# Attention over 512 short sequences: keys and queries projected for four tiles at once, and another order of work at the start and the end

## The chip, the cores and the metric

The kernel runs on the 8 cores of one Trainium2 chip. Every core takes 64 of the 512 sequences and works alone; nothing is exchanged between cores. The metric is the time on the device of the slowest core, in microseconds (us). The cores start together and share the chip's memory (HBM).

## The reference

For each sequence `x` (64 tokens of 128 values) and each of 8 heads of width 32:

```python
Q = jnp.einsum('bnd,hdk->bhnk', x, W_Q)
K = jnp.einsum('bnd,hdk->bhnk', x, W_K)
V = jnp.einsum('bnd,hdk->bhnk', x, W_V)
scores = jnp.einsum('bhnk,bhmk->bhnm', Q, K) * SCALE
attn = jax.nn.softmax(scores, axis=-1)
ctx = jnp.einsum('bhnm,bhmk->bhnk', attn, V)
ctx = ctx.transpose(0, 2, 1, 3).reshape(x.shape[0], x.shape[1], H * ATT)
res = x @ W_res
return jax.nn.relu(ctx + res)
```

All in float32, with B, N, D = 512, 64, 128 and H * ATT = 256.

## The kernel before

A core holds 4096 tokens: 32 tiles of 128 tokens (two sequences each), taken as 16 pairs of tiles (a pair is 256 tokens). `LAST` is 15, the last pair. `x` comes in transposed, in five loads.

Projections are made exact enough with three products each (`three_products`, L277): inputs and weights are split into a rounded part (`_hi`) and the rest (`_lo`), and lo*hi + hi*lo + hi*hi are summed in PSUM. The rounding of `x` is done by ScalarE (pairs 0 to 3) and VectorE (the later ones, L621), the rest by GpSimd (`rest_x`, L228; pair 0 by VectorE).

For one pair TensorE (PE) does this: `project_keys` and `project_queries` (two chunks of 128 weight columns each, times three products, with 256 tokens as the moving side: 12 matmuls of 128x256), the scores in two halves (`first_scores`, `second_scores`, L321, small fp32 matmuls on 32 rows and 64 columns of the array), `project_vr` (values and residual, 6 matmuls of 128x512), and, five steps later, `attend` (L381: attention weights times values, 32 fp32 matmuls of 32 queries each, which the trace shows as 64 records, since an fp32 matmul is two instructions, each with a weight load of its own).

VectorE (DVE) takes for each pair: `maxima` (L558), `shift` (L567 or L573), a transpose of 32x32 blocks (L582), the rounding of a later pair, and of the pair five steps back the reciprocal of the sums and the scaling (`context`, L587 and L593). ScalarE (ACT) copies keys and queries (L442, L446), values (L463, four copies) and residual (L465) out of PSUM, does the exponential (L474), and the final relu (`finish`, L489). The turned attention weights are moved by 16 DMAs of 64 KB for two pairs (`move_blocks`, L169; 10 issued by SyncE, 6 by GpSimd). GpSimd adds the residual (L251). SyncE stores four tiles (512 KB) at a time (`store`, L175), and at the end two, one, and one.

The order is written out by hand. PE at step s: for s below 5, scores of s, keys and queries of s+1, values of s-1. From 5 on: `attend(s-5)`, first half of the scores, keys of s+1, second half, queries of s+1, values of s-1. The last two pairs have no DMA transposition: PE turns them (`transpose`, L364), and ScalarE writes the exponentials straight to where `attend` reads them (L480). Step 15: attend 10, first scores, values of 14, attend 11, second scores, values of 15, transpose 14. After it: attend 12, transpose 15, attend 13, 14, 15. The last pair is finished in halves (L601, L606, L616, L494), and ScalarE issues the last store (L533).

`keep_busy` (L391) gives PE matmuls of zeros that nobody reads: 8 before the first projection, 2 and 2 around the first queries, 3 and 3 around those of pair 1.

PSUM is four areas of two banks: keys and queries (`kq_banks`), scores, values and residual (`vr_banks`), context. Each is held once, so each is freed by the copy out of it before the next use.

Of the kernel before, what the change touches and what calls it, by code (L numbers as in the profile page):

```python
# [7 lines left out]
def build_attention_program(nc: bass.Bass, x_t: bass.AP, w_t: bass.AP, out: bass.AP):  # L8

# [13 lines left out]
    F = out.shape[1]  # L23
    N, ATT = 64, 32
    H = F // ATT
    HP = H // 2
# [17 lines left out]
    V_RING, R_RING, C_RING, P_RING, O_RING = 4, 4, 4, 3, 3  # L44
# [4 lines left out]
    with ctx:  # L49
# [16 lines left out]
        qT = [sb(f"qT{i}", [128, CHUNKS, PAIR]) for i in range(2)]  # L66
        kT = [sb(f"kT{i}", [128, CHUNKS, PAIR]) for i in range(2)]
# [37 lines left out]
        queries_copied = sem("queries_copied")  # L105
        first_keys_copied = sem("first_keys_copied")
# [33 lines left out]

        def vr_psum(q):

            return (kq_banks if q == LAST - 1 else vr_banks)[:, :].rearrange("p (u n) -> p u n", u=2)
# [5 lines left out]
        def ctx_of(q):  # L149
            banks = {LAST - 2: vr_banks, LAST: kq_banks}.get(q, ctx_banks)  # L150
            return banks[:, :].rearrange("p (u n) -> p u n", u=2)[:, :, 0:H * (ATT + 1)].rearrange(
                "p u (h e) -> p u h e", h=H)

# [20 lines left out]
        def _(sp):  # L174
# [6 lines left out]
            def step(s):  # L181
# [3 lines left out]
                for q in CTX_PAIRS.get(s, []):  # L185
                    if q % 2 == 1 and q < LAST:
# [11 lines left out]
            store(TILES - 4, 2, finished, LAST)  # L198
# [3 lines left out]
            for i in range(O_RING):  # L202
                stores = len(range(i, groups, O_RING)) + (2 if (groups - 1) % O_RING == i else 0)
# [3 lines left out]
        def _(pool):  # L207
# [46 lines left out]
            def step(s):  # L254
# [6 lines left out]
                if s + 4 < PAIRS:  # L261
                    rest_x(s + 4)
# [4 lines left out]
            rest_x(2)  # L267
            split_vr_weights()
            set_zeros(v_blocks[2:])
            set_ones()  # L270
            rest_x(3)
# [4 lines left out]
        def _(pe):  # L276
# [10 lines left out]
            def project_keys(q):  # L287
# [3 lines left out]
                else:  # L291
                    pe.wait_ge(x_split, q)
                if q == 2:

                    pe.wait_ge(first_keys_copied, 1)
                    pe.wait_ge(queries_copied, 1)
                elif q > 2:
                    pe.wait_ge(queries_copied, q)
# [12 lines left out]

            def score_rows(q, i):

                for c in range(CHUNKS):
                    for u in range(2):
                        for b in range(TB):
                            for j in range(2):
                                g = 2 * j + i
                                rows = slice(ATT * g, ATT * g + ATT)
                                tok = slice(u * TILE + b * N, u * TILE + b * N + N)  # L320
                                last = nc.tensor.matmul(score[j][N * b:N * b + N, u, 2 * c + i, :],  # L321
                                                        qT[q % 2][rows, c, tok], kT[q % 2][rows, c, tok],
# [3 lines left out]
            def first_scores(q):  # L326
                pe.wait_ge(queries_copied, q + 1)
# [11 lines left out]
            def project_vr(q):  # L339
# [4 lines left out]
                elif q == LAST - 1:  # L344
                    pe.wait_ge(queries_copied, PAIRS)
# [22 lines left out]
            def attend(q):  # L368
# [5 lines left out]
                if q == LAST - 2:  # L374
                    pe.wait_ge(vr_copied, PAIRS)
                elif 1 <= q < LAST:
                    pe.wait_ge(scaled, q if q < LAST - 1 else q - 1)
                for u in range(2):
                    for hp in range(HP):
                        for n in range(QB):  # L380
# [295 lines left out]
```

## Time and profile before

| | |
|---|---|
| time, median of 3 runs | 109.71 us (109.55 to 110.16) |
| the profiled execution | 108.76 us |
| its span on the cores, first to last instruction | 106.3 to 107.0 us |
| PE busy | 96.0 us, 90% |
| DVE busy | 77.8 us, 73% |
| ACT busy | 77.5 us, 72% |
| POOL (GpSimd) busy | 58.2 us, 54% |
| granted PE clock, mean of the cores | 0.978 to 0.989 |
| DMA over the span | 14.50 MB, 135 GB/s |

The profile is that of core 3, one of the two slowest. Its span is 107.0 us; 1.8 us of the execution's 108.76 lie around it. A busy PE is not a PE at its peak, as a matmul's recorded duration overlaps that of the next; the distance between starts says what one costs in a stream.

### The profile page before, as it was taken

The page shows a single profiled execution, that of the slowest core. Times are in us where ns is not written, and L with a number is a line of the kernel's source. Part 1 is how long each engine was busy: PE and PEld are TensorE (multiplying, and loading weights), DVE is VectorE, ACT ScalarE, POOL GpSimd, SP SyncE. Part 2 cuts the span into 40 slices and gives each one's busy share as a digit, 9 for nine tenths or more (in the row PEclk, how much of TensorE's full clock was granted, in tenths as well). Part 3 has the DMA queues.
Part 4 walks back from the last instruction along what each step waited for, and adds up shares of the span by engine and source line. Part 5 has one row for each costly group of instructions (what it writes and reads, how often), then busy time and mean ns, then how long its engine had stood idle before and what let it go on. Part 6 is the DMA issues. An engine that isn't in the chain of part 4 may idle for free.

```text
span 107.0 us, 5320 instructions; the slowest of 8 cores (106.3 to 107.0 us)
## 1 busy us (share of the span) xinstructions
PE 96.0 (90%) x2370; PEld 77.6 (72%) x2370; DVE 77.8 (73%) x101; ACT 77.5 (72%) x151; POOL 58.2 (54%) x92
## 2 busy tenths in 40 slices
PE   5999999999999999999999999999999999977100
PEld 2367697887988887878797878787878878867000
DVE  1535998988986979797979797979696736654730
ACT  4130677898987797969696969696979759796310
POOL 7008976591396198609870897079504952244400
PEclk9999999999999999999999999999999999999985
DMA  1889800084065217453655273466436452714991
GB/s 37 232 156 195 348 18 6 25 234 131 8 189 165 54 29 198 136 176 84 193 143 164 91 198 109 136 152 167 139 80 227 127 169 75 198 35 137 208 214 39
DMA packets 10135, 14.50 MB, mean 135 GB/s; under 512 B 2080, under 2 KB 6688, under 8 KB 9984
## 3 DMA queue, kind: packets, MB, share of 16 engines
q1 hardware_dynamic: 8480, 11.15, 37.6%
q0 software_dynamic: 1344, 2.76, 9.9%
q8 instruction: 18, 0.29, 1.3%
q10 hardware_dynamic: 288, 0.26, 0.8%
q14 instruction: 5, 0.04, 0.2%
HBM read 2.62 MB, written 4.19 MB: 64 GB/s over the span
## 4 chain that ended last, share of the span: by engine, by line
PE 90%; issue 3%; DVE 2%; ACT 1%
PE kq_banks L284 26%; PE vr_banks L284 21%; PE score_banks L321 19%; PE ctx_banks L381 14%; PE ctx_banks L391 5%; PE kq_banks L381 1%; PE vr_banks L381 1%; PE score_banks L364 1%; PE kq_banks L364 1%; DVE context_sb L593 1%; ACT qT L446 1%; DVE context_sb L606 0%; DVE out_sb L616 0%; ACT out_sb L494 0%; DVE zeros L637 0%
## 5 line engine op out<-in xcount | busy, mean ns | idle before, releaser
L463 ACT ACTIVATE v_blocks<-vr_banks 64x256 f32<-64x256 f32 x60 | 23.0, 383 | 10.6 <-PE vr_banks L284 9.5
L558 DVE TENSOR_REDUCE row_max<-score_banks 128x16 f32<-128x1024 f32 x16 | 19.6, 1223 | 11.6 <-PE score_banks L321 11.6
L251 POOL TENSOR_TENSOR out_sb<-res_sb,context_sb 128x512 f32<-128x512 f32 x15 | 19.2, 1282 | 14.7 <-DVE context_sb L593 14.7
L234 POOL TENSOR_TENSOR x_lo<-x_in,x_hi 128x256 fp32r<-128x256 f32 x15 | 11.0, 736 | 22.9 <-DVE x_hi L621 17.6
L321 PE MATMUL score_banks<-kT,qT 32*64 32x64 f32 x1024 | 22.2, 223 | 0.7 <-ACT qT L446 0.2
L169 POOL DMA_DIRECT2D probs_t<-probs x42 | 20.9, 505 | 3.2 <-ACT probs L474 3.2
L321 PEld LDWEIGHTS score_banks<-kT,qT 32*64 32x64 f32 x1024 | 17.8, 132 | 5.9 <-ACT qT L446 2.0
L284 PE MATMUL kq_banks<-x_hi,w_lo 128*128 128x256 f32 x60 | 19.7, 328 | 0.0
L381 PEld LDWEIGHTS ctx_banks<-v_blocks,probs_t 128*32 128x32 f32 x896 | 13.7, 110 | 6.0 <-issue 5.9
L582 DVE STREAM_TRANSPOSE turned<-shifted 128x1024 f32<-128x1024 f32 x14 | 17.4, 1246 | 0.5
L567 DVE TENSOR_TENSOR shifted<-score_banks,row_max 128x1024 f32<-128x1024 f32 x14 | 17.1, 1225 | 0.5
L381 PE MATMUL ctx_banks<-v_blocks,probs_t 128*32 128x66 f32 x896 | 16.1, 222 | 1.3 <-DVE context_sb L593 1.3
L284 PE MATMUL kq_banks<-x_lo,w_hi 128*128 128x256 f32 x60 | 17.0, 283 | 0.0
L284 PE MATMUL kq_banks<-x_hi,w_hi 128*128 128x256 f32 x60 | 16.9, 281 | 0.0
L474 ACT ACTIVATE probs<-turned 128x1024 f32<-128x1024 f32 x14 | 14.7, 1049 | 0.7 <-DVE turned L582 0.7
L284 PEld LDWEIGHTS kq_banks<-x_hi,w_lo 128*128 128x128 f32 x60 | 11.3, 188 | 2.5 <-DVE w_lo L543 0.7
L284 PE MATMUL vr_banks<-w_lo,x_hi 128*128 128x512 f32 x30 | 12.0, 399 | 0.0
L284 PE MATMUL vr_banks<-w_hi,x_lo 128*128 128x512 f32 x30 | 11.8, 394 | 0.0
L284 PE MATMUL vr_banks<-w_hi,x_hi 128*128 128x512 f32 x30 | 11.7, 389 | 0.0
L284 PEld LDWEIGHTS kq_banks<-x_lo,w_hi 128*128 128x128 f32 x60 | 11.3, 189 | 0.1
L284 PEld LDWEIGHTS kq_banks<-x_hi,w_hi 128*128 128x128 f32 x60 | 11.3, 188 | 0.0
L446 ACT ACTIVATE qT<-kq_banks 128x512 f32<-128x512 f32 x15 | 9.0, 599 | 3.2 <-PE kq_banks L284 3.1
(61 smaller groups left out, 112.2 us busy)
## 6 DMA issues: line engine op xcount, KB each, us to landing
probs_t<-probs SPq DMA_DIRECT2D x70, 64.0 KB, 2.5
out<-out_sb SPq DMA_DIRECT2D x7, 512.0 KB, 4.2
probs_t<-probs POOLq DMA_DIRECT2D x42, 64.0 KB, 2.2
x_in<-x_t SPq DMA_DIRECT2D x1, 1024.0 KB, 11.8
x_in<-x_t SPq DMA_DIRECT2D x1, 512.0 KB, 9.1
w_in<-w_t SPq DMA_DIRECT2D x2, 128.0 KB, 3.1
x_in<-x_t SPq DMA_DIRECT2D x1, 256.0 KB, 4.9
w_in<-w_t SPq DMA_DIRECT2D x1, 256.0 KB, 7.0
```

The costliest lines, as they stand in the source:

```text
L169: eng.dma_start(probs_t[g % P_RING][to:to + BLOCK, n, :, :, :].rearrange("p u hp k -> p (u hp k)"), probs[g % 2][BLOCK * n:BLOCK * n + BLO ...
L234: nc.gpsimd.tensor_tensor(x_lo[:, c], x_in[:, c], x_hi[:, c].bitcast(fp32), ALU.subtract).then_inc(x_split, 1)
L251: nc.gpsimd.tensor_tensor(out_sb[i][:, u, :], res_sb[q % R_RING][:, :, :], context_sb[q % C_RING][:, :, :], ALU.add).then_inc(added, 1)
L284: last = nc.tensor.matmul(psum, stationary, moving, start=(n == 0), stop=(n == 2))
L321: last = nc.tensor.matmul(score[j][N * b:N * b + N, u, 2 * c + i, :], qT[q % 2][rows, c, tok], kT[q % 2][rows, c, tok], start=True, stop=True)
L381: last = nc.tensor.matmul(ctx_of(q)[BLOCK * n:BLOCK * n + BLOCK, u].rearrange("p (j hp) e -> p j hp e", j=2)[:, :, hp, :], probs_t[q // 2 ...
L446: nc.scalar.activation(qT[q % 2][:, :, :], query_psum(q), ACT.Copy).then_inc(queries_copied, 1)
L463: nc.scalar.activation(v_blocks[q % V_RING][64 * j:64 * j + 64, :, b, :, j, 0:ATT], v[:, :, j, :, :], ACT.Copy)
L474: nc.scalar.activation(probs[q // 2 % 2][:, :, u, :].rearrange("p c u k -> p c (u k)"), turned[q % 2][:, :, :], ACT.Exp, scale=SCALE).then ...
L558: nc.vector.tensor_reduce(out=row_max[q % 2][:, :], in_=score_banks[:, :].rearrange("p (h k) -> p h k", k=N), axis=AX.X, op=ALU.max).then_ ...
L567: last = nc.vector.tensor_tensor(shifted[q % 2][:, :].rearrange("p (kh h k) -> p h kh k", kh=2, h=2 * H), score_banks[:, :].rearrange("p ( ...
L582: nc.vector.transpose(turned[q % 2][:, :, :].rearrange("p c q -> p (c q)"), shifted[q % 2][:, :]).then_inc(turns_made, 1)
```

## The change

- Pairs 2 to 15 are taken as seven groups of two pairs. Keys and queries of a group are projected with 512 tokens as the moving side (`project_group`): keys in the even step, queries in the odd one, chunk 0 between the two halves of the scores and chunk 1 behind the second half (in steps 0 to 4 both behind). `qT` and `kT` hold two pairs each. ScalarE copies them with one instruction for four tiles. The first group (pairs 2 and 3) has its keys projected in step 0.
- `x` is prepared one pair earlier: ScalarE rounds pair 3 before it copies the keys of pair 1, GpSimd does `rest_x(3)` before the value weights, DVE and GpSimd take pairs 4 and 5 both in step 0.
- `keep_busy` is 4 before the first projection, 1 between keys and queries of pair 0, 1 behind the scores of pair 0, and none elsewhere (18 matmuls become 6).
- At the end: no projection of keys or queries in step 14, and values of 14 go there. In step 15: first scores, attend 10, values of 15, attend 11, second scores, transpose 14. The areas of PSUM that pairs 13 and 15 use for the context are others.
- Pair 14's attention takes 64 queries in one matmul (16 in place of 32), and the exponentials of pairs 14 and 15 are written in another layout (`flat_probs`).
- The residual of the last pair is added straight from PSUM, so its copy is dropped; `res_sb` has five buffers in place of four.
- Pairs 10 to 14 are stored one by one (256 KB each) as they are finished.

```diff
-    V_RING, R_RING, C_RING, P_RING, O_RING = 4, 4, 4, 3, 3
+    WIDE = {LAST - 1}
+    SINGLE_STORES = range(LAST - 5, LAST)
+    V_RING, R_RING, C_RING, P_RING, O_RING = 4, 5, 4, 3, 3
...
-        qT = [sb(f"qT{i}", [128, CHUNKS, PAIR]) for i in range(2)]
-        kT = [sb(f"kT{i}", [128, CHUNKS, PAIR]) for i in range(2)]
+        qT = [sb(f"qT{i}", [128, CHUNKS, 2 * PAIR]) for i in range(2)]
+        kT = [sb(f"kT{i}", [128, CHUNKS, 2 * PAIR]) for i in range(2)]
...
-            banks = {LAST - 2: vr_banks, LAST: kq_banks}.get(q, ctx_banks)
+            banks = {LAST - 2: kq_banks, LAST: score_banks}.get(q, ctx_banks)
...
                 for q in CTX_PAIRS.get(s, []):
-                    if q % 2 == 1 and q < LAST:
+                    if q in SINGLE_STORES:
+                        store(2 * q, 2, finished, q + 1)
+                    elif q % 2 == 1 and q < LAST:
                         store(2 * q - 2, GT, finished, q + 1)
...
-                if s + 4 < PAIRS:
-                    rest_x(s + 4)
+                if s == 0:
+                    rest_x(4)
+                if s + 5 < PAIRS:
+                    rest_x(s + 5)
...
+            def wait_for_group_keys(g):
+                pe.wait_ge(x_split, 2 * g + 1)
+                if g == 1:
+                    pe.wait_ge(first_keys_copied, 1)
+                    pe.wait_ge(queries_copied, 1)
+                else:
+                    pe.wait_ge(queries_copied, query_copies(2 * g - 1))
+
+            def wait_for_group_queries(g):
+                pe.wait_ge(group_keys_copied, g)
+
+            def project_group(s, c):
+                g, first = s // 2 + 1, s % 2 * F + c * 128
+                if c == 0 and s % 2 == 0:
+                    wait_for_group_keys(g)
+                elif c == 0:
+                    wait_for_group_queries(g)
+                last = three_products(group_psum[:, c, :], slice(first, first + 128), group_columns(g), False)
+                if c == 1:
+                    last.then_inc(queries_projected if s % 2 else keys_projected, 1)
...
             def step(s):
-                if s < LAG:
+                if s < LAST:
+                    if s >= LAG:
+                        attend(s - LAG)
                     first_scores(s)
+                    if LAG <= s < LAST - 1:
+                        project_group(s, 0)
                     second_scores(s)
+                    if LAG <= s < LAST - 1:
+                        project_group(s, 1)
                     if s == 0:
-                        keep_busy(3)
-                    project_keys(s + 1)
-                    project_queries(s + 1)
-                    if s == 0:
-                        keep_busy(3)
-                    else:
+                        keep_busy(1)
+                        project_keys(1)
+                        project_queries(1)
+                    if s < LAG:
+                        project_group(s, 0)
+                        project_group(s, 1)
+                    if s > 0:
                         project_vr(s - 1)
-                elif s < LAST:
...
+                    if s == LAST - 1:
+                        project_vr(s)
+                elif s == LAST:
                     first_scores(s)
-                    project_vr(LAST - 1)
+                    attend(LAST - 5)
+                    project_vr(LAST)
                     attend(LAST - 4)
                     second_scores(s)
-                    project_vr(LAST)
                     transpose(LAST - 1)
...
-            keep_busy(8)
+            keep_busy(4)
             project_keys(0)
-            keep_busy(2)
+            keep_busy(1)
             project_queries(0)
-            keep_busy(2)
...
+            def copy_group_keys(g):
+                act.wait_ge(keys_projected, g + 2)
+                if g >= 2:
+                    act.wait_ge(scored, 2 * g - 2)
+                nc.scalar.activation(kT[g % 2][:, :, :], group_psum, ACT.Copy).then_inc(group_keys_copied, 1)
...
-                if 1 <= s < LAST:
-                    copy_keys(s + 1)
-                    copy_queries(s + 1)
+                if s % 2 == 0 and 2 <= s < LAST - 1:
+                    copy_group_keys(s // 2 + 1)
+                elif s % 2 == 1 and s < LAST - 1:
+                    copy_group_queries(s // 2 + 1)
...
-                nc.vector.tensor_tensor(out_sb[g % O_RING][:, 2 + u, :], res_sb[LAST % R_RING][:, u, :],
+                nc.vector.tensor_tensor(out_sb[g % O_RING][:, 2 + u, :], vr_psum(LAST)[:, u, F:2 * F],
...
-                if s + 4 < PAIRS:
-                    round_x(s + 4)
+                if s == 0:
+                    round_x(4)
+                if s + 5 < PAIRS:
+                    round_x(s + 5)
```

## Rows read from the trace of the kernel before

**Rows 1.** The page: the chain that ended last, by engine.
```profile
PE 90%; issue 3%; DVE 2%; ACT 1%
```
**Rows 2.** Chain in order of time (start, us, what): step 5, four of its six pieces.
```profile
29.78 1.07 PE ctx_banks L381 x64
30.85 0.62 PE score_banks L321 x32
31.47 0.91 PE kq_banks L284 x6
...
33.91 1.38 PE vr_banks L284 x6
```
**Rows 3.** Timeline, PE, steps 1 and 2: matmuls of 256 columns, then 512.
```profile
13.69 0.28 PE L284 MATMUL kq_banks<-x_lo,w_hi 128*128 128x256 f32 x1
...
14.87 0.28 PE L284 MATMUL kq_banks<-x_hi,w_hi 128*128 128x256 f32 x1
...
15.23 0.40 PE L284 MATMUL vr_banks<-w_hi,x_lo 128*128 128x512 f32 x1
...
16.16 0.39 PE L284 MATMUL vr_banks<-w_hi,x_hi 128*128 128x512 f32 x1
```
**Rows 4.** Timeline of the start, core 3: start, us, engine, line, what.
```profile
1.26 3.60 PE L391 MATMUL ctx_banks<-zeros 128*128 128x512 bf16 x8 [1.26 <-DVE zeros L637]
...
4.68 0.41 PE L284 MATMUL kq_banks<-x_hi,w_lo 128*128 128x256 f32 x1
...
11.64 2.01 POOL L218 MEMSET v_blocks<- 128x1056 f32 x2
...
12.95 0.85 DVE L621 CAST x_hi<-x_in 128x256 fp32r<-128x256 f32 x1
```
**Rows 5.** Timeline of PE at the start, core 7.
```profile
5.28 0.41 PE L284 MATMUL kq_banks<-x_hi,w_hi 128*128 128x256 f32 x1
...
5.92 0.41 PE L284 MATMUL kq_banks<-x_hi,w_hi 128*128 128x256 f32 x1
```
**Rows 6.** Chain of core 3 in order of time: `keep_busy` in step 0.
```profile
9.19 0.75 PE ctx_banks L391 x3
...
11.37 0.66 PE ctx_banks L391 x3
```
**Rows 7.** Groups by line and shape (count | busy us, mean ns): DVE, ACT.
```profile
L558 DVE TENSOR_REDUCE row_max<-score_banks 128x16 f32<-128x1024 f32 x16 | 19.6, 1223 | 11.6 <-PE score_banks L321 11.6
...
L567 DVE TENSOR_TENSOR shifted<-score_banks,row_max 128x1024 f32<-128x1024 f32 x14 | 17.1, 1225 | 0.5
...
L446 ACT ACTIVATE qT<-kq_banks 128x512 f32<-128x512 f32 x15 | 9.0, 599 | 3.2 <-PE kq_banks L284 3.1
```
**Rows 8.** Timeline of the end, core 3: PE, DVE, ACT, and the last store.
```profile
96.25 1.18 ACT L489 ACTIVATE out_sb<-out_sb 128x512 f32<-128x512 f32 x2
...
96.99 1.14 PE L381 MATMUL ctx_banks<-v_blocks,probs_t 128*32 128x66 f32 x64 [1.34 <-DVE context_sb L593]
97.91 1.14 PE L381 MATMUL kq_banks<-v_blocks,probs_t 128*32 128x66 f32 x63
...
101.12 0.24 PE L381 MATMUL kq_banks<-v_blocks,probs_t 128*32 128x66 f32 x1 [2.07 <-issue]
...
103.00 0.35 ACTq L533 DMA_DIRECT2D out<-out_sb  x1
```
**Rows 9.** Timeline of the end, core 2: the last store's issue.
```profile
104.54 0.35 ACTq L533 DMA_DIRECT2D out<-out_sb  x1
```
**Rows 10.** The page, DMA queues (packets, MB, share): the instructions' own.
```profile
q8 instruction: 18, 0.29, 1.3%
```
**Rows 11.** Windows, core 3: busy by engine, then PE clock, DMA share, GB/s.
```profile
94.00:97.50 3.50, 2.16 (x106) 1.85 (x108) 1.55 (x3) 3.43 (x7) 2.01 (x2) 1.00 0.05 8
97.50:104.50 7.00, 1.79 (x107) 1.49 (x96) 3.62 (x8) 1.99 (x4) 1.81 (x2) 0.95 0.94 217
104.50:107.00 2.50, 0.00 (x0) 0.00 (x0) 0.00 (x0) 0.00 (x0) 0.00 (x0) 0.50 0.11 32
```

More of the change, by code:

```diff
@@ L105, in build_attention_program @@
         queries_copied = sem("queries_copied")
+        group_keys_copied = sem("group_keys_copied")
         first_keys_copied = sem("first_keys_copied")
@@ L197, in _ @@
                 step(s)
-            store(TILES - 4, 2, finished, LAST)
             store(TILES - 2, 1, last_finished, 1)
@@ L202, in _ @@
             for i in range(O_RING):
-                stores = len(range(i, groups, O_RING)) + (2 if (groups - 1) % O_RING == i else 0)
+                stores = sum(3 if g == groups - 1 else 2 if 2 * g in SINGLE_STORES else 1
+                             for g in range(i, groups, O_RING))
                 sp.wait_ge(stored[i], 16 * stores)
@@ L267, in _ @@
             rest_x(2)
+            rest_x(3)
             split_vr_weights()
@@ L379, in attend @@
                     for hp in range(HP):
-                        for n in range(QB):
+                        for n in range(0, QB, 2 if q in WIDE else 1):
+                            to = slice(BLOCK * n, BLOCK * (n + 2) if q in WIDE else BLOCK * (n + 1))
+                            if q in DMA_PAIRS:
+                                stationary = probs_t[q // 2 % P_RING][:, n, 2 * q % GT + u, hp, :]
+                            else:
+                                stationary = flat_probs(q)[:, u, hp, to]
                             last = nc.tensor.matmul(
-                                ctx_of(q)[BLOCK * n:BLOCK * n + BLOCK, u].rearrange(
-                                    "p (j hp) e -> p j hp e", j=2)[:, :, hp, :],
-                                probs_t[q // 2 % P_RING][:, n, 2 * q % GT + u, hp, :],
-                                v_blocks[q % V_RING][:, u, n // 2, hp, :, :], start=True, stop=True)
+                                ctx_of(q)[to, u].rearrange("p (j hp) e -> p j hp e", j=2)[:, :, hp, :],
+                                stationary, v_blocks[q % V_RING][:, u, n // 2, hp, :, :], start=True, stop=True)
                     last.then_inc(attended, 1)
@@ L462, in copy_vr @@
                     for j in range(2):
-                        nc.scalar.activation(v_blocks[q % V_RING][64 * j:64 * j + 64, :, b, :, j, 0:ATT],
-                                             v[:, :, j, :, :], ACT.Copy)
-                nc.scalar.activation(res_sb[q % R_RING][:, :, :], vr_psum(q)[:, :, F:2 * F],
-                                     ACT.Copy).then_inc(vr_copied, 1)
+                        last = nc.scalar.activation(v_blocks[q % V_RING][64 * j:64 * j + 64, :, b, :, j, 0:ATT],
+                                                    v[:, :, j, :, :], ACT.Copy)
+                if q < LAST:
+                    last = nc.scalar.activation(res_sb[q % R_RING][:, :, :], vr_psum(q)[:, :, F:2 * F], ACT.Copy)
+                last.then_inc(vr_copied, 1)
             def exp(q):
```

52 lines of the change are left out of this document (25 added, 27 removed).

## The prediction

> **What bounds the kernel now.** First the chain that ended last, by engine: PE holds 90% of it [rows 1]. In order of time it is a row of PE pieces without gaps [rows 2]: attend 1.07, half of the scores 0.62, keys 0.91, again 0.62 and 0.91 for the other half and the queries, values 1.38. Together 5.51 us, the step that returns nine times (steps 5 to 13; step 14 is alike). So in the middle only shorter PE work shortens the kernel, and no wait of another engine does. Two stretches differ. At the start PE waits for data and for ScalarE's copies, with matmuls of zeros between. At the end, three things lie side by side: PE's last work, DVE and ACT finishing pairs, and the stores. I read the end in windows: DMAs are almost idle from 94.0 to 97.5 (share 0.05, 8 GB/s) and full from 97.5 to 104.5 (0.94, 217 GB/s), 1.52 MB [rows 11]. That is pairs 10 to 15 (6 x 0.26 = 1.57 MB). Core 3 issues its last store at 103.00, core 2 at 104.54 [rows 8, 9], and yet both spans end within 0.1 us of each other (107.0 and 106.9): the stores' drain sets the end, and the last issue only if it is over 1.5 us later.
>
> **Projections with 512 columns.** In a stream, matmuls of 256 columns start (14.87 - 13.69) / 10 = 0.118 us apart, those of 512 columns (16.16 - 15.23) / 4 = 0.2325 apart [rows 3]. Two of the former cost 0.236, so a pair saves 0.0035 us. 84 matmuls replace 168: -0.3 us over the kernel. The 0.21 us by which keys between score halves (0.91) exceed 6 x 0.118 is a changeover, and the changeovers stay as many. Bounds -0.3 and 0. The weight loads, of which half go, are hidden behind the matmuls already; that is why this part, the largest in the code, brings so little.
>
> The Trainium skill (TensorE: Matmul & The Clock Gate, Back-to-back issue gap) gives about 131 ns for a sustained matmul of 512 columns where loads and matmuls overlap; by that the 84 would cost 11.0 us. The rows' 0.2325 makes it 19.5, and the trace does not agree with the page.
>
> **ScalarE's copies** of keys and queries (0.60 each for 128x512 [rows 7]) become half as many of double size: between 1.0 and 1.2 each. ScalarE has spare time in each step. What matters is a new latency: in odd steps the queries of the next two pairs are copied before `first_scores` of the next step. Behind them PE has values and attend, 1.38 + 1.07 = 2.45 us [rows 2], so 1.2 is covered; without cover it would cost up to 1.2 in every second step. The new wait of the queries for `group_keys_copied` holds the second half of the scores behind it, and DVE's maxima behind that; the keys were finished 3 us and more earlier. In the early steps cover is values alone, 1.38, still enough. GpSimd's `rest_x` now follows six DMA issues in even steps, but works a step further ahead: nothing. `res_sb`, `qT`, `kT` sizes: nothing.
>
> **The start.** The 8 matmuls of zeros take 3.60 us from 1.26 on, 0.43 to 0.45 each, and the first projection is recorded at 4.68 [rows 4]. Three later ones take 0.75 or 0.66 in the chain [rows 6], 0.22 to 0.25 each. So PE begins at the lower level (512 columns at 1.2 GHz are 0.427 us) and is at 2.4 GHz afterwards; the granted clock in the windows shows the same two levels at the end, 0.50 after PE has stopped [rows 11]. Core 7, with PE at work since 1.26, still runs at the lower level at 5.28 to 5.92: (5.92 - 5.28) / 3 = 0.213 per 256 columns [rows 5]. With 4 matmuls PE works until about 3.0 and pauses to 4.68. I take it that the rise then comes only after the queries of pair 0. Ten of the twelve matmuls of pair 0 that were fast cost 0.213 - 0.118 = 0.095 more each, and the last one's end some 0.13: +1.1. Bounds: 0, if the clock rises as before, and much more if it stays down through the scores (a rival).
>
> `keep_busy` in step 0 falls from 1.41 [rows 6] to one, 0.25: -1.16. What hid behind the second three was ScalarE's copy of pair 1's queries; now the first group's keys (6 x 0.2325 = 1.40) hide it. They are work done ahead and are given back in step 14, which has no projections of this kind.
>
> DVE rounds two pairs in step 0 in place of one. The first took 0.85 us while GpSimd's memsets ran (11.64 to 13.65) [rows 4]. The same memsets shift later with the start, behind `rest_x(3)`, and now meet both. DVE had a few tenths to spare there: maxima of pair 1 follow directly, and `first_scores(2)` waits for shift. Between 0 and 0.6; I take +0.4.
>
> **The end.** Storing 10 alone moves 0.26 MB from the full stretch to the quiet one: 0.26 / 0.217 = -1.2 us. The queue then starts on pair 11. Before, relu of 11 and 12 ran from 96.25 to 97.43 [rows 8], and the full stretch began at 97.5. After: values of 15 stand ahead of the second scores of 15, so these end about 1.3 us later against PE's sum, and maxima plus shift (1.22 + 1.23 [rows 7]) follow; transpose 15 then waits some 0.8 us for shift. But step 14's work and the lost zeros give most of that back, and I find the relu of 11 at about 96.5: -0.3, bounds -0.6 and +0.5. SyncE's queue meets its stores in the order in which pairs are finished; it issues five where there were two and a half, 0.5 us each, while the data of one takes 1.2: nothing.
>
> PE itself: before, its last matmul pair came after 2.07 us of "issue" on core 3 (63 of 64, then one at 101.12 [rows 8]). Every core shows it at exactly this instruction. The gap ahead of attend 14 (1.34 us to 96.99 [rows 8]) is put down to DVE, but lies 128 + 127 records earlier, matmuls and loads counted, plus a wait: 256 instructions. The instruction queue carried 18 packets, 0.29 MB: 16 KB each [rows 10]. So PE waited for its next block of instructions, behind the stores. The change takes away 12 matmuls of zeros, 84 of projection and 32 records of pair 14, each with its load: 256 instructions, and 7 waits by my count. The last matmul thus sits 7 instructions ahead of a boundary, and one falls inside attend 13. The last wait goes; a new one of 0 to 1 us may stand in attend 13. By pieces PE ends near 98.1 and the last store is issued near 101.9 rather than 103.0 to 104.5, ahead of the drain: no further gain, no loss.
>
> The Trainium skill (Runtime: NRT & Kernel Launch, Instruction fetch mechanics) has blocks of 16 KiB, 256 instructions, with the crossing mostly hidden. The packets agree; the 2.07 us do not agree with "mostly hidden".
>
> Pair 14 with 64 queries: 16 matmuls in place of 32. Between 0.53 (cost per record as in 1.07 / 64) and 1.07 (cost by columns). DVE's contexts of 13 and 14 are later than this: nothing. The dropped copy of the last residual (0.60 on ACT) shortens ACT's queue ahead of exponentials that wait for PE anyway: nothing.
>
> **Sum.** Projections -0.3, clock +1.1, zeros -1.16, casts +0.4, drain -1.2 - 0.3: -1.46. On the profiled execution 108.76 - 1.46 = 107.3 (span 105.5). The median before, 109.71, is 0.95 above the profiled one; with the same difference 108.3.
>
> **The rivals.**
> A, the forecast: 107.4 to 109.1, chance 0.53.
> B, the clock rises as before in spite of the pause: the 1.1 is not paid, 107.2. For it: nothing in the trace shows what a short pause costs. Chance 0.12.
> C, slower: the clock stays at 1.2 GHz through step 0 and into step 1, until about 12 us. Then the scores of pair 0 (two halves of 0.62, up to double: +1.2), pair 1's twelve (+1.14), and part of the group's keys (up to 6 x 0.2 = 1.2) are paid too: +2.3 to 3.5, so 110.6 to 111.8. It decides from a further 1.4 us on, that is if the rise comes after about 11 us. For it: core 7, late even with PE busy. Against: from 4.68 on PE has only one short gap, for the copy of the queries. Chance 0.13.
> D, the end doesn't move: the drain begins later by what it has less to carry, since transpose 15 waits for shift, or a block of instructions comes 1 to 2 us late in attend 13. Then 109.71 + 0.04 = 109.8. Against: the bytes. Chance 0.20.
> E, the projections gain after all: the 0.2325 was measured with `x` standing and weights moving, and with the weights standing a matmul of 512 columns may cost less, at the least the 0.118 of one of 256. Up to 84 x 0.118 = 9.9 us, so 98.4 or more. Against it: 0.118 is just half of 0.2325, as if only columns counted. Chance 0.02. (The page's 131 ns would lie near this rival.)
>
> Faster by over 0.5% (what a measurement of this kernel can tell from no change; under 109.16): A 0.51, B 0.12, D 0.04, E 0.02, together 0.69. Within 0.5%: A 0.02, D 0.12, C 0.02: 0.16. Slower (over 110.26): C 0.11, D 0.04: 0.15. The range runs from B's 107.2 less the bound of the drain (-0.3) to where half of C begins: 106.8 to 110.5.
>
> **What would show it.** Steps 5 to 13 at 5.48 to 5.51 us in the chain. Matmuls of 256 columns of pair 0 about 0.213 apart throughout and 0.118 from pair 1 on. The first scores 1.1 us later than before, step 2's about 1.7 later. Casts of over 0.6 us. Transpose 15 waiting for shift. No lone last matmul of PE. DMAs at work between 94 and 97, and a full stretch of some 6 us. Wrong would make it: a step of other length, a clock that stays low past 9 us, or a full stretch as long as before.

## The result, and the profile after

| | before | after |
|---|---|---|
| time, median of 6 runs each | 109.56 us (109.34 to 110.16) | 111.08 us (109.66 to 111.91) |
| ratio, 95% interval | | 1.0096 (1.0049 to 1.0144) |
| the profiled execution | 108.76 us | 109.66 us |
| spans of its cores | 106.3 to 107.0 us | 105.6 to 107.9 us |

The change made the kernel slower, by 1.0% (1.4% by the two medians); forecast were 108.3 and a range of 106.8 to 110.5. The ratios, here and below, leave out every run over 1.5% above the fastest of its kernel, the medians leave out none, and `a_keep6` and `a_late4` have no ratio, as it would leave out what they study. The profiled execution is the quickest of the six. Over all six the spans of single cores go from 104.7 to 110.1, with a median of 107.5 (before: 107.2 in 136 spans of a later comparison). The typical core has hardly changed; the slowest of eight, which is the time, has.

The chain of the page is core 0's. PE holds 80% of it in place of 90% [rows 1]. The page's line of the chain by engine, and that of the instruction queue [rows 10]:

```profile
PE 80%; ACT 7%; issue 4%; DMA 3%; DVE 2%; POOLq 1%; POOL 1%
...
q8 instruction: 17, 0.28, 1.2%
```

The start, timeline of PE on core 2 (start, us, engine, line, what, and in brackets the idle time ahead of it). It answers to [rows 3 to 5]:

```profile
5.23 0.41 PE L308 MATMUL kq_banks<-x_hi,w_lo 128*128 128x256 f32 x1
5.44 0.41 PE L308 MATMUL kq_banks<-x_lo,w_hi 128*128 128x256 f32 x1
...
7.39 0.41 PE L308 MATMUL kq_banks<-x_hi,w_hi 128*128 128x256 f32 x1
8.49 1.48 PE L362 MATMUL score_banks<-kT,qT 32*64 32x64 f32 x64 [0.69 <-ACT qT L488]
...
10.36 0.28 PE L308 MATMUL vr_banks<-x_hi,w_hi 128*128 128x256 f32 x1
10.48 0.28 PE L308 MATMUL vr_banks<-x_hi,w_lo 128*128 128x256 f32 x1
```

This is the forecast: all of pair 0 at 0.21 apart (1.2 GHz), the scores in 1.48, pair 1 at 0.12 (2.4 GHz). Five cores (2, 3, 4, 6, 7) compute these scores in 1.47 or 1.48 us. The chain of core 0, in order of time (start, us, what), shows the rival C:

```profile
4.70 1.77 PE kq_banks L308 x6
...
8.89 1.17 PE score_banks L362 x32
...
10.11 1.13 PE score_banks L362 x32
11.24 3.10 PE vr_banks L308 x12
14.34 2.53 PE kq_banks L308 x6
```

Scores 1.17 and 1.13 in place of 0.74 each, pair 1 in 3.10, the group's keys in 2.53 where at 2.4 GHz they take 1.6. Cores 0, 1 and 5 have it, and the time, 111.08, lies in the range that C had (110.6 to 111.8). What the start costs a core is read from where `attend` 0 begins: at 29.4 to 30.5 before; after, at 30.6 to 30.9 on cores 2, 4 and 7, 31.6 and 32.1 on 3 and 6, and at 32.4, 33.3 and 34.2 on 1, 5 and 0.

The middle: attend 0 to attend 9 begin 5.48 apart on every core read (5.51 before), steps 2 to 4 take 4.35 (4.41 before).

The end, chain of core 2 [rows 8]:

```profile
90.53 1.02 PE kq_banks L405 x8
91.56 0.95 issue
92.50 1.14 PE ctx_banks L428 x64
...
94.67 0.70 PE kq_banks L428 x35
95.36 1.48 issue
96.84 0.68 PE kq_banks L428 x29
```

The lone last matmul is gone on every core. In its place a gap stands in attend 13 (on core 2 after 35 of 64 records; 0.65 to 1.48 us on six cores, four of them above the 1 us that the forecast had as its bound), and one that wasn't thought of, 0.95, ahead of attend 12. The timeline of SyncE's queue on core 2 tells what attend 12 waited for, the moves of the turned weights of pairs 12 and 13:

```profile
83.19 7.81 SPq L189 DMA_DIRECT2D probs_t<-probs  x10
91.05 5.22 SPq L199 DMA_DIRECT2D out<-out_sb  x3
```

The tenth is issued by 91.00, and attend 12 begins at 92.50; on the cores 1, 2, 4 to 7 it begins 1.5 us behind that point. Before, on core 3, SyncE ended at 90.74 and attend 12 began at 92.26, directly behind the transposition and 1.5 behind SyncE (SyncE's queue; the chain):

```profile
82.52 8.22 SPq L169 DMA_DIRECT2D probs_t<-probs  x10
```

```profile
91.40 0.87 PE kq_banks L364 x8
92.28 1.28 PE ctx_banks L381 x64
```

The trace has the landing of the last move on some cores, and there attend 12 begins 0.1 us behind it: before on cores 1, 3, 5 and 7 (core 3: 92.17 and 92.26), so the moves were just in time (on core 0 they landed 1.0 earlier), and after on cores 1, 3, 5 and 7. On core 3 of after the gap is 2.34, on core 0 it is 2.02. On core 3 the last move, issued from 90.96 on, takes 3.7 us to land where the others take 2.0, and it lands at 94.62; attend 12 begins at 94.71. The view of its last two moves:

```profile
DMA to landing us min/median/max: 2.0/2.8/3.7
```

On core 0 attend 12 begins 3.0 behind SyncE's last, no landing is recorded, and what it waited for is open. On core 3 the clock falls in the gap (windows: busy by engine, PE clock, DMA share, GB/s) [rows 11]:

```profile
94.00:96.00 2.00, 1.29 (x49) 1.32 (x53) 0.16 (x1) 0.04 (x1) 0.00 (x0) 0.52 0.66 193
96.00:98.00 2.00, 2.00 (x35) 1.70 (x25) 0.95 (x2) 0.28 (x1) 0.12 (x1) 0.62 0.01 5
```

No stretch of the DMAs is full for seven microseconds any more. The last store is issued at 102.0 to 105.2, and every core ends 2.8 to 3.9 behind it (before: 2.2 to 4.7). The spread of this distance has shrunk from 2.5 to 1.1 us, as it would if the last issue sets the end.

### The profile page after: what moved, and what is told of

Same layout as the page of the kernel before. It is cut to its first block, busy times and chain, and to the rows that moved or that the text cites. A ratio compares the mean times of both kernels' runs of the same rounds, so it can differ in the third digit from the quotient of the medians.

```text
span 107.9 us, 5035 instructions; the slowest of 8 cores (105.6 to 107.9 us)
## 1 busy us (share of the span) xinstructions
PE 96.3 (89%) x2241; PEld 74.6 (69%) x2242; DVE 76.8 (71%) x101; ACT 76.0 (70%) x136; POOL 58.1 (54%) x92
## 4 chain that ended last, share of the span: by engine, by line
PE 80%; ACT 7%; issue 4%; DMA 3%; DVE 2%; POOLq 1%; POOL 1%
PE kq_banks L308 27%; PE vr_banks L308 21%; PE score_banks L362 19%; PE ctx_banks L428 11%; ACT v_blocks L517 4%; DMA w_in<-w_t 3%; POOLq L53 1%; ACT res_sb L521 1%; PE kq_banks L428 1%; ACT out_sb L545 1%; POOL out_sb L273 1%; PE score_banks L405 1%; DVE context_sb L651 1%; ACT out_sb L550 1%; ACT qT L488 1%
## 5 line engine op out<-in xcount | busy, mean ns | idle before, releaser
L362 PE MATMUL score_banks<-kT,qT 32*64 32x64 f32 x1024 | 23.1, 229 | 1.2 <-ACT qT L488 0.7
L428 PEld LDWEIGHTS ctx_banks<-v_blocks,probs_t 128*32 128x32 f32 (+1 forms) x864 | 13.7, 111 | 6.3 <-issue 6.2
L428 PE MATMUL ctx_banks<-v_blocks,probs_t 128*32 128x66 f32 (+1 forms) x864 | 15.9, 222 | 2.0 <-issue 2.0
L308 PE MATMUL kq_banks<-x_hi,w_lo 128*128 128x512 f32 (+1 forms) x32 | 16.0, 499 | 1.5 <-DVE w_lo L601 1.5
L308 PE MATMUL kq_banks<-x_lo,w_hi 128*128 128x512 f32 (+1 forms) x32 | 13.3, 415 | 0.0
L308 PE MATMUL kq_banks<-x_hi,w_hi 128*128 128x512 f32 (+1 forms) x32 | 13.1, 411 | 0.0
L545 ACT ACTIVATE out_sb<-out_sb 128x512 f32<-128x512 f32 x15 | 9.4, 625 | 2.3 <-POOL out_sb L273 2.3
L651 DVE TENSOR_TENSOR context_sb<-ctx_banks,inv_sum 128x512 f32<-128x512 f32 x14 | 9.7, 691 | 0.5
L499 ACT ACTIVATE qT<-kq_banks 128x1024 f32<-128x1024 f32 x7 | 7.2, 1026 | 3.8 <-PE kq_banks L308 3.8
L495 ACT ACTIVATE kT<-kq_banks 128x1024 f32<-128x1024 f32 x7 | 7.2, 1024 | 3.7 <-PE kq_banks L308 3.7
(62 smaller groups left out, 102.0 us busy)
```

Source lines behind the costliest of these rows:

```text
L308: last = nc.tensor.matmul(psum, stationary, moving, start=(n == 0), stop=(n == 2))
L428: last = nc.tensor.matmul(ctx_of(q)[to, u].rearrange("p (j hp) e -> p j hp e", j=2)[:, :, hp, :], stationary, v_blocks[q % V_RING][:, u, n ...
L651: nc.vector.tensor_tensor(context_sb[q % C_RING][:, :, :].rearrange("p u (h k) -> p u h k", h=H), ctx_of(q)[:, :, :, 0:ATT], inv_sum[q % 2 ...
```

## The experiments

Theory 1: the shorter row of zeros ahead of the first projection costs more than the 1.1 us of the forecast, since on each core by itself the clock may rise late, and the slowest core counts. Theory 2: what the end should have given is lost at the moves. The rival of both: a step of the middle, or the drain, got worse. All ratios are to the kernel before on the same chip.

### The zeros

Before, with four zeros first. `b_keep4`:

```diff
-            keep_busy(8)
+            keep_busy(4)
```

> The kernel before with 4 matmuls of zeros ahead of the first projection in place of 8, nothing else. Theory 1 (PE's pause from about 3.1 to 4.5 us lets the clock stay low, on some of the eight cores through the scores of pair 0 and beyond, and the slowest core is the time): 1 to 3 us slower than before, 110.5 to 112.5, with first score halves of 1.17 us rather than 0.74 on one to four cores of a run. Rival (the late clock of the changed kernel comes from the other edits at its start): within 0.3 us of before.

110.83 us, ratio 1.011 (1.007 to 1.015). Its typical core is slower by as much: the median of its 48 spans is 108.3, where it is 107.2 before. After, with eight, `a_keep8`, is the same edit the other way round.

> The changed kernel with 8 matmuls of zeros ahead of the first projection, as before; the other zeros stay at one and one. Theory 1: the pause is gone, all cores run pair 0's scores at 0.74 us a half, and the time falls by 2 to 3 us, to 108.3 to 109.0. Rival (the two missing zeros around the queries matter as much): some cores still late, 110 or more. By the count of instructions 8 more put the last matmul behind the boundary of a block again, so I expect one or two lone last matmuls of PE after a gap of 1 us or more, which did not show in the changed kernel.

108.66 us, ratio 0.989 (0.985 to 0.993): 2.4 us below after, and quicker than before. Its first scores take 1.47 or 1.48 on all cores and start at 7.5 to 8.3. So the four zeros alone cost 1.2 us in the old kernel and 2.4 in the new (1.0 and 2.3, if the first is taken by the medians and the second by the ratios), and they alone turn the sign. The median of the spans of `a_keep8` is 105.9, against 107.5 of after. As expected, a late end of PE's row is back: its last two matmuls come behind a gap of 1.3 to 2.4 us on all cores, so the zeros gain in spite of it. In `b_keep4` core 1 has the slow start and ends last, at 108.9 (timeline of PE):

```profile
9.35 2.35 PE L321 MATMUL score_banks<-kT,qT 32*64 32x64 f32 x64
```

Six zeros, `a_keep6`:

```diff
-            keep_busy(4)
+            keep_busy(6)
```

> The changed kernel with six matmuls of zeros ahead of the first projection in place of four; nothing else differs. PE then stands still for some 0.7 to 0.8 us ahead of the first projection, against about 1.6 with four (111.08 us) and 0.1 to 0.3 with eight (108.66 us). If what costs the time is how long PE stands still, in proportion: 109.9, with fewer cores than before that compute both halves of the first scores at the lower clock (2.35 us). If any work up to 3.9 us is enough: 108.7 with all eight cores at 1.5 us. If any pause is too much: 111.1, with one or more cores at 2.35.

110.49 us, the median of 11 runs (108.34 to 111.28). The timeline of PE on core 0 and on core 2, same execution:

```profile
1.27 2.74 PE L436 MATMUL ctx_banks<-zeros 128*128 128x512 bf16 x6 [1.27 <-DVE zeros L697]
5.53 0.39 PE L436 MATMUL ctx_banks<-zeros 128*128 128x512 bf16 x1
7.31 1.48 PE L362 MATMUL score_banks<-kT,qT 32*64 32x64 f32 x64 [0.69 <-ACT qT L488]
```

```profile
1.26 2.74 PE L436 MATMUL ctx_banks<-zeros 128*128 128x512 bf16 x6 [1.26 <-DVE zeros L697]
6.07 0.65 PE L436 MATMUL ctx_banks<-zeros 128*128 128x512 bf16 x1
8.69 2.35 PE L362 MATMUL score_banks<-kT,qT 32*64 32x64 f32 x64 [0.69 <-ACT qT L488]
```

Both had worked from 1.26 to 4.00 and begun the first projection within 0.01 us of each other (4.49 and 4.50). From 5.05 on the matmuls of core 0 are 0.12 apart (2.4 GHz); those of core 2 are at the distances of 1.2 GHz until 16.07. In this execution cores 0, 1, 4, 6 and 7 span 104.0 to 105.7 (median 105.1), and 2, 3 and 5 span 106.6 to 108.8 (108.0). So it is a draw for each core, an outcome that differs between cores with the same work, worth some 3 us, and its odds depend on the zeros. Neither "any work is enough" nor a rule for all cores alike holds.

Is it the pause, or too little work? `a_late4` has four zeros, begun later:

```diff
-            nc.vector.memset(zeros[:, :], 0.0).then_inc(zeros_set, 1)
+            nc.vector.memset(zeros[:, :], 0.0)
+            nc.vector.memset(pad[:, :], 0.0).then_inc(zeros_set, 1)
```

> The changed kernel with its four matmuls of zeros begun later: DVE writes a scratch tile of 1,400 elements a partition (some 1.4 us, at the rate of the zeros' own 0.27 us) ahead of the signal that PE waits for. PE then works on zeros from about 2.7 to 4.4 us and goes on to the first projection with 0.2 to 0.3 us between, as with eight zeros, but with half their work behind it, which is what the changed kernel has (111.08 us). Theory 1, the pause of 1.6 us delays the rise of the clock: all cores compute the first scores in 1.5 us again, 108.7. Theory 2, what counts is how much PE has done, or since when it is at work: 111 or more, with one or more cores at 2.35 us and a start of the first scores at 9.0 or later on every core.

110.81 us over 6 runs (108.00, four of 110.04 to 111.17, and 116.56). PE works on zeros from 2.73 to 4.62; on core 5 the first projection is recorded at 4.35, without a pause, and still it computes the first scores in 2.35, as core 7 does. So slow starts come without the pause too. Theory 2 had the first scores at 9.0 or later on every core, and that isn't so either: they start at 7.6 to 9.3, and six cores take 1.48 for them. What decides for one core stays open; what the profiles show is the count of cores with first scores of 2.35:

| | cores at 2.35 |
|---|---|
| four zeros: `after`, `b_keep4`, `a_moves` | 3, 1 and 7 of 8 |
| six zeros (`a_keep6`); four, late (`a_late4`) | 3 and 2 of 8 |
| eight zeros: before and all other kernels here (10 profiles) | 0 of 80 |

In `b_keep4` three more cores take 1.52 to 1.75, so that there the clock rose within the scores.

Without the zeros in step 0 and between the first keys and queries, `a_keep800`:

```diff
-            keep_busy(4)
+            keep_busy(8)
             project_keys(0)
-            keep_busy(1)
             project_queries(0)
...
-                        keep_busy(1)
```

> The changed kernel with 8 matmuls of zeros first and none between keys and queries of pair 0 nor behind its scores. Against the run with 8, 1 and 1 (108.7): two matmuls less on the chain (0.2 us each), and by the count of instructions the last matmul is again ahead of the boundary of a block, so the two lone last matmuls and the 1.3 to 2.4 us ahead of them are gone. Gap of 0.8 us ahead of attend 12 and the one inside attend 13 stay. 107.8 to 108.4. If the time stays at 108.7, the late last block costs nothing because the drain of the stores decides.

108.12 us, ratio 0.984 (0.980 to 0.988), hardly told apart from `a_keep8`, as the intervals overlap. It isn't free of the draw either: in its profiled execution (111.59) core 6 waits 1.82 us for GpSimd in step 0, a gap in which nothing multiplies any more, and goes on at half speed (timeline of PE; 0.42 apart where 0.23 is full speed):

```profile
13.01 0.50 PE L308 MATMUL kq_banks<-x_hi,w_lo 128*128 128x512 f32 x1 [1.82 <-POOL x_lo L256]
...
13.88 0.63 PE L308 MATMUL kq_banks<-x_hi,w_lo 128*128 128x512 f32 x1
14.30 0.63 PE L308 MATMUL kq_banks<-x_lo,w_hi 128*128 128x512 f32 x1
...
15.29 2.35 PE L362 MATMUL score_banks<-kT,qT 32*64 32x64 f32 x64
```

Why these zeros cost so little shows the timeline of DVE in after, core 2:

```profile
10.03 1.23 DVE L616 TENSOR_REDUCE row_max<-score_banks 128x16 f32<-128x1024 f32 x1 [3.23 <-PE score_banks L362]
11.29 1.22 DVE L625 TENSOR_TENSOR shifted<-score_banks,row_max 128x1024 f32<-128x1024 f32 x1
12.55 1.25 DVE L640 STREAM_TRANSPOSE turned<-shifted 128x1024 f32<-128x1024 f32 x1
13.72 1.34 DVE L679 CAST x_hi<-x_in 128x256 fp32r<-128x256 f32 x2
14.98 1.21 DVE L616 TENSOR_REDUCE row_max<-score_banks 128x16 f32<-128x1024 f32 x1
16.22 1.22 DVE L625 TENSOR_TENSOR shifted<-score_banks,row_max 128x1024 f32<-128x1024 f32 x1
```

A row without a gap, and the scores of pair 2 follow at 17.59. PE waits for DVE here, whether it multiplies zeros or not. From the first scores to those of pair 2 it is 9.10 us on core 2, in `a_keep8` too (7.75 to 16.85), and in `a_keep800`, without these zeros, 9.09 on core 1 (7.86 to 16.95), against 8.76 before.

### The moves

ScalarE issues four of SyncE's ten last moves, `a_moves`:

```diff
-                    move_blocks(sp, (s - 1) // 2, SP_BLOCKS, moved)
+                    move_blocks(sp, (s - 1) // 2, range(6) if s == LAST - 1 else SP_BLOCKS, moved)
...
+                    if s == LAST - 1:
+                        act.wait_ge(exped, s)
+                        move_blocks(act, (s - 1) // 2, range(6, 10), moved)
```

> The changed kernel; of the ten moves of pairs 12 and 13 that SyncE issues, ScalarE issues four (right behind the exponential of pair 13). Theory 2 (attend 12 waits for the landing of SyncE's tenth move, some 1.5 us behind its issue, since step 14 lost its 1.8 us of projections): SyncE's last of these moves is issued about 3 us earlier, the idle time ahead of attend 12 (0.75 us on most cores) is gone, PE ends 0.7 us earlier and the kernel is 0.3 to 0.8 us faster than the changed one, still at 110 or above because of the clock. Rival (a block of instructions is late there): the gap stays.

110.62 us, ratio 1.007 (1.005 to 1.010). The gap ahead of attend 12 goes, but the four issues hold ScalarE for 2.56 to 2.74 us, and values of 15 then wait 1.45 to 1.58 on all cores for its copies; seven cores had the slow start besides. It moved the wait. So GpSimd takes the four (`range(6, 16)` in its call in place of `POOL_BLOCKS`, and the two counts that are waited for follow), on top of `a_keep800`: `a_keep800_pool2`.

> The same, and GpSimd (0.5 us an issue) takes four of the ten moves of pairs 12 and 13 that SyncE issues (0.75 us each); ScalarE, whose four issues took 2.6 us and held up the values of pair 13, has none. Theory 2: attend 12 starts directly behind transpose 14 with no wait, values of 15 aren't late either; PE ends 0.8 us earlier and the kernel gains 0.3 to 0.8 us on the run without this: 107.3 to 107.9. Rival (the moves don't matter, the stores' drain decides): no gain.

106.63 us, ratio 0.972 (0.970 to 0.975). GpSimd issues its ten in 4.90 us (0.49 each), where SyncE's ten took 6.89 to 8.14 in after. The end of its core 3, chain:

```profile
89.47 1.11 PE ctx_banks L428 x64
...
92.75 1.24 DVE shifted L629
...
94.03 1.09 PE score_banks L405 x8
```

The wait ahead of attend 12 is gone, and what is left is DVE's shift of 15 ahead of transpose 15. ScalarE in the same role with eight zeros (`a_keep800_moves`, expected at 107.3 to 108.3) gave 108.66, ratio 0.985 (0.980 to 0.990), no gain on `a_keep800`. The control is the same edit in the kernel before, `b_pool2`:

> The kernel before, with GpSimd taking four of SyncE's last ten moves. In it attend 12 waited at most 0.4 us, on two of the cores. Theory 2: at most 0.3 us faster, as step 14 still has its projections; so the edit is worth something only together with the change. If it gains 1 us or more here too, the moves held up more than attend 12.

109.57 us, ratio 1.000 (0.998 to 1.002). The moves cost nothing before; the edit is worth 1.5 us (108.12 to 106.63; 1.2 by the ratios) once the end is shorter. So theory 2 holds, but the gain is more than the 0.3 to 0.8 that was expected. A second wait shrank along with it: the gap in attend 13 is 0.69 to 1.79 us on seven cores of `a_keep800`, and 0.25 to 0.81 on five of this version. How much of the gain is its share isn't shown.

### The boundary of an instruction block

The kernel before without the two zeros behind the first queries, that is four instructions fewer. `b_drop2`:

```diff
             project_queries(0)
-            keep_busy(2)
```

> The kernel before without the two matmuls of zeros behind the queries of pair 0 (4 instructions less, hidden behind a copy of ScalarE). Theory of blocks: the last matmul is now ahead of the boundary and no longer alone at the end; the gap of 1.5 to 3.2 us ahead of it disappears on every core, and the gap ahead of attend 14 moves 4 instructions on, to just inside it. The time falls by little, 0 to 0.6 us, as the drain ended last. Rival (the last matmul is held up by something else, such as the stores' traffic): it stays alone.

109.55 us, ratio 1.000 (0.998 to 1.002). Timeline of PE at its end, core 3:

```profile
96.53 0.22 PE L381 MATMUL ctx_banks<-v_blocks,probs_t 128*32 128x66 f32 x1
97.81 1.07 PE L381 MATMUL ctx_banks<-v_blocks,probs_t 128*32 128x66 f32 x60 [1.05 <-issue]
...
98.73 1.13 PE L381 MATMUL kq_banks<-v_blocks,probs_t 128*32 128x66 f32 x63
```

The lone last matmul is gone, and the gap ahead of attend 14 has moved to behind its first matmul, on all eight cores, with nothing else changed: the gaps belong to a count of instructions. (The Trainium skill, Runtime: NRT & Kernel Launch, Instruction fetch mechanics, has blocks of 256 instructions; the move agrees, the 1.05 us does not agree with its "mostly hidden".) And it gained nothing: the DMAs were full behind PE's end, as the stores' drain would have it; a window of core 3:

```profile
100.00:102.00 2.00, 0.00 (x0) 0.00 (x0) 1.90 (x5) 0.58 (x2) 1.26 (x1) 1.00 1.05 228
```

### The other terms, each undone in the quickest version (106.63)

The stores of pairs 10 to 13 in fours and twos again, `c_four_stores` (`SINGLE_STORES = range(LAST - 1, LAST)`):

> The quickest version so far (eight zeros at the start, none in step 0, GpSimd taking four of the ten last moves; 106.6 us) with the pairs 10 to 13 stored in groups of four and two again, in place of one by one. It tests the largest term of the prediction, the drain (-1.2 us). If the stores' bytes would be the bound again once PE ends early, theory 1: the full stretch of the DMAs is back (about 6 to 7 us at 217 GB/s) and the kernel takes 107.4 to 108.0, with the last issue 1 us or more ahead of where it would have to be. Theory 2, the last store's issue sets the end at 100 to 101.5 whatever lies in the queues before it: the same 106.6, within 0.3.

107.37 us, ratio 0.984 (0.979 to 0.988): +0.74 by the medians, +1.2 by the ratios. Its core 3 issues the last store at 100.43, 0.9 earlier than core 3 of the quickest version, and ends 0.9 later; the windows are full:

```profile
100.00:102.00 2.00, 0.00 (x0) 0.00 (x0) 0.00 (x0) 0.40 (x2) 0.00 (x0) 1.00 1.12 239
102.00:104.00 2.00, 0.00 (x0) 0.00 (x0) 0.00 (x0) 0.00 (x0) 0.00 (x0) 0.68 1.01 191
```

Projections by 256 columns, `c_256`:

```diff
-                last = three_products(group_psum[:, c, :], slice(first, first + 128), group_columns(g), False)
+                for h in range(2):
+                    last = three_products(group_psum[:, c, h * PAIR:(h + 1) * PAIR], slice(first, first + 128),
+                                          columns(2 * g + h), False)
```

> The same quickest version (106.6 us) with the same order of work, but each group's keys and queries computed by matmuls of 256 columns again, 168 in place of 84. It tests the projections' term alone. Prediction: 0.0035 us for each pair of matmuls, so +0.3 us, 106.9, with the pieces in the middle within 0.05 us of those of the version with 512 columns. Rival E of the prediction, that 512 columns cost less than two of 256 with standing weights: much slower, 1 us or more. A third case: the 168 instructions move the boundaries of the instruction blocks, so a gap of 0.6 to 1.3 us moves from attend 13 to another piece of PE's tail, and the time changes by up to that in either direction with the middle unchanged.

106.59 us, ratio 0.976 (0.972 to 0.979), where the quickest version has 0.972 (0.970 to 0.975): the medians show no difference, the ratios 0.3 us within overlapping intervals, so the expected 0.3 is neither shown nor refuted in the time. The steps are 5.51 and 4.41 again, as before the change, so 512 columns do shorten the middle by 9 x 0.03 + 3 x 0.06 = 0.4 us. The edit doesn't leave the end as it was: on five cores a wait of 0.50 to 0.86 us stands ahead of attend 12 again, put down to the moves on four of them, and the gap in attend 13 has gone to attend 14 (0.3 to 0.5 on three cores), which is the third case of the expectation. The 0.4 doesn't reach the end: from attend 0 to the last store's issue it is 70.0 to 70.7 us on the cores of `c_256`, 69.7 to 70.8 in the quickest version.

Values of 15 behind the second scores, `c_order`:

```diff
-                    project_vr(LAST)
                     attend(LAST - 4)
                     second_scores(s)
+                    project_vr(LAST)
```

> The same quickest version (106.6 us) with values of 15 behind the second half of the scores of 15, as before the change, in place of ahead of it. It tests the wait of transpose 15 for shift (0.50 to 0.78 us in the quickest version). Theory 1, that the order costs that wait: scores of 15 end 1.3 us earlier, the wait goes, and with it up to 0.5 us: 106.1 to 106.4. Theory 2, PE's tail has another wait right behind (moves, or its next block of instructions in attend 13): the wait goes but is found again there, 106.6 within 0.3.

107.33 us, ratio 0.981 (0.977 to 0.986): slower, against both expectations (three runs at 106.6 to 107.0, three at 107.7 to 107.9). The wait for shift is gone, and another stands in its place on all eight cores, of attend 11 directly behind attend 10 (timeline of PE, core 6):

```profile
88.98 1.14 PE L428 MATMUL ctx_banks<-v_blocks,probs_t 128*32 128x66 f32 x64 [1.20 <-DVE context_sb L649]
```

From attend 0 to the last issue it is 70.1 to 70.5 us, the same, and the median of its 48 spans is 104.35, that of `c_256`. So its typical core isn't slower. Whether the slowest one is, or drew worse, stays open.

## Why the prediction was wrong

The forecast is 2.8 us too low (108.3 and 111.1), and the experiments divide this in two. Without its +1.1 for the clock it would have been 107.2; with eight zeros the measured time is 108.66 (`a_keep8`, which pays the late last matmuls besides). So 1.5 us are missed by the other terms, and the rest, 1.3 us, is the clock term: 2.4 in place of 1.1.

**The clock, +1.1.** The mechanism was right, and the size about right for a core that draws well: on the five such cores the first scores start at 8.43 to 9.21 (before, on all eight, 7.45 to 8.47), with pair 0 at 1.2 GHz throughout, and in the old kernel four zeros cost the typical core 1.1. Wrong was the step that made one event of it, "B .12, C .13", for the whole kernel. Each core draws; three of eight drew C in the profiled execution, and the time is that of the slowest. [Rows 4, 5] already had one core unlike another. What four zeros cost is 2.4 us in the new kernel, not 1.1. The five cores that drew A span 105.6 to 106.9, with a median of 106.1 (the same cores before: 106.3 to 107.0, median 106.9; forecast 105.5). Why a core draws one or the other stays open.

**`keep_busy` in step 0, -1.16, and the casts, +0.4.** Both terms were taken from PE's sum, in a stretch where DVE's row comes last. From the first scores to those of pair 2, before had 0.4 us of slack on DVE (core 2: shift ends at 16.20, scores at 16.59; timelines of DVE and PE):

```profile
14.97 1.23 DVE L567 TENSOR_TENSOR shifted<-score_banks,row_max 128x1024 f32<-128x1024 f32 x1
```

```profile
16.59 1.48 PE L321 MATMUL score_banks<-kT,qT 32*64 32x64 f32 x64
```

So removing zeros could gain no more than that, and the second cast (1.34 for both, 0.61 for one before) took more. The same row also hid the keys done ahead: step 2 began 0.6 to 1.8 us later on four of the five good cores (2.85 on the fifth) where 1.7 was forecast. The casts hid a second draw, whose size the bound of 0.6 missed. Their end follows GpSimd's: on all eight cores of the quickest version the second cast ends 0.15 us behind the second memset of 128x1056, whenever the first began. Core 3 of it (timelines of DVE and GpSimd):

```profile
12.76 3.04 DVE L677 CAST x_hi<-x_in 128x256 fp32r<-128x256 f32 x2
```

```profile
13.62 2.04 POOL L240 MEMSET v_blocks<- 128x1056 f32 x2
```

The memsets end at 13.4 to 15.7 there, and attend 0 begins 15.7 to 15.8 behind them on each of the eight, at 29.2 to 31.4. So in this version the start is timed by GpSimd's row, through DVE's.

**"They are work done ahead and are given back in step 14."** Given back they were, but PE then met the last moves, just in time before and now 0.2 to 2.3 us late. The prediction weighed SyncE's queue for its stores and found "nothing"; the moves ahead of them it didn't weigh, and that was this step's error. The issue of ten moves in 8.22 us was a row of the trace before; what it was to be compared with was not PE's old time of arrival but the new one.

**Projections, -0.3.** Measured 0.4 in the middle. Right, and the rival E is refuted by `c_256`. In the time it isn't told apart from nothing.

**The drain, -1.2 - 0.3.** Right in kind: spread stores give 0.7 to 1.2 once PE's end is early enough. What they gave in after itself no run shows. PE ends there at 99.3 to 102.4, where the forecast had 98.1, so the last issue, at 102.0 to 105.2 where 101.9 was forecast, takes over: rival D's place, though not its 109.8.

**The instruction blocks.** Right in place: no lone last matmul on any core, and a new gap in attend 13. It is up to 1.48 us, beyond the bound of 1, which was rival D's condition. The forecast's "no further gain, no loss" rested on the drain being last, and with the drain gone a gap there is paid.

**Transpose 15 waiting 0.8 for shift.** 0.48 on core 1 of after, 0.50 to 0.79 on all cores of the quickest version. What it costs isn't shown, as `c_order` put a wait of 1.20 in its place.

## What to carry to other kernels

On several cores the time is the largest of several draws: where a row of the trace differs from core to core, give its cost the chance that any of the cores pays it, not that one does. Taking filler work out of a stretch gains only what the next engine's row leaves free, so write down each engine's row for that stretch before subtracting. And when a change brings an engine to a point earlier, compare every wait there with the new time of arrival: a transfer that was just in time is the next bound.

## What the runs showed of the hardware that was not expected

- Two cores of one execution, with the same zeros and first projections 0.01 us apart, had their clock up 11 us apart (`a_keep6`, cores 0 and 2: 5.05 and about 16). The granted clock doesn't tell: core 5 of after, one of the slow starters, has the highest mean of its execution, 0.998, and on core 0 the window from 1 to 9 us, in which its matmuls are 0.21 apart, reads 1.00. The distance between starts tells.
- The issue of ten 64 KB moves takes SyncE 6.9 to 8.1 us in after, 0.5 to 0.6 each but for one of 1.0 to 2.2 on every core; GpSimd takes 4.9 for ten, 0.49 each, and ScalarE 2.6 to 2.7 for four, in the same stretch of the kernel.
- Such a move, issued last, lands 2.0 us behind the start of its issue on cores 1, 5 and 7 of after, and 3.7 on core 3; the matmuls that wait for it begin 0.1 us behind the landing on all four.
- Two casts of 128x256 on DVE took 0.6 us on core 0 of after, 1.3 on core 2, and 3.04 on core 3 of the quickest version. Where GpSimd's memsets of 128x1056 ran beside them, the second ended 0.15 us behind the memsets (five cores of after, seven of `a_keep8`, eight of the quickest version).
- Four instructions fewer at the start moved a gap of 1 us at the end from ahead of a row of matmuls to behind its first, on all eight cores.
